# Third batch's routing moved ahead of the last two units' second norm, with their head scaling on ScalarE

### What does this kernel compute?

```python
x = layernorm(x + mamba(x))                      # scan with 16 states
x = layernorm(x + mlstm(x, ctx, ctx))            # 4 heads, each normalised to
                                                 # (h - mean) * rsqrt(var + eps) * outnorm_weight
logits = x @ gate_w                              # 8 experts, top 2 chosen, softmax gates
h = silu(x @ w1[e]) * (x @ w3[e])
x = layernorm(x + sum over the 2 chosen e of weight_e * (h @ w2[e]))
```

### What was edited?

VectorE no longer scales the heads of the last two units. It makes one small tensor of shifts per unit (`head_shift`), and ScalarE applies scale and shift, one instruction per tile and head (`heads_normed`). VectorE chooses the third batch's experts ahead of the head weights and places that batch ahead of `norm2_scale`. ScalarE takes that batch's exponential, and TensorE its ranks, earlier in their programs.

```diff
+        hshift = sb("hshift", NQ * H)
...
+            def heads_normed(u):
+                first, n = UNITS[u]
+                act.wait_ge(hshift_done, u - (B - 1) + 1)
+                for i in range(first, first + n):
+                    for h in range(H):
+                        m = i % NQ * H + h
+                        ins = act.activation(hbuf[:, i % NQ, h, :], tot[:, i // NQ % 2, i % NQ, h, 0:DH], ACT.Identity,
+                                             bias=hshift[:, m:m + 1], scale=rsy[:, m:m + 1])
+                ins.then_inc(heads_done, 1)
...
             norm2_turned(B - 2)
             for u in range(B - 1, len(UNITS)):
+                heads_normed(u)
+            router_exp(B - 2)
+            for u in range(B - 1, len(UNITS)):
                 norm2_apply(u)
             for u in range(B - 1, len(UNITS)):
                 norm2_turned(u)
-            router_exp(B - 2)
             router_exp(B - 1)
...
+            def head_shift(u):
+                first, n = UNITS[u]
+                part = slice(first % NQ * H, (first % NQ + n) * H)
+                dve.wait_ge(rs_done, head_asked[u])
+                dve.scalar_tensor_tensor(hshift[:, part], mv[:, part, 0], -1.0, rsy[:, part], ALU.mult,
+                                         ALU.mult).then_inc(hshift_done, 1)
...
             head_stats(B)
             for u in range(B - 1, len(UNITS)):
-                head_apply(u)
+                head_shift(u)
+            take_logits(B - 2)
+            route_first(B - 2)
+            route_second(B - 2)
+            route_gates(B - 2)
             for u in range(B - 1, len(UNITS)):
                 head_weights(u)
             for u in range(B - 1, len(UNITS)):
                 norm2_stats(u)
-            take_logits(B - 2)
-            route_first(B - 2)
+            route_place(B - 2)
             for u in range(B - 1, len(UNITS)):
                 norm2_scale(u)
-            route_second(B - 2)
-            route_gates(B - 2)
-            route_place(B - 2)
             first_rows()
...
             logits(B - 2)
+            ranks(B - 2)
             turn_norm2(B - 1)
-            ranks(B - 2)
             turn_norm2(B)
```

More of the change, by code:

```diff
@@ L428, in decoder_kernel @@
         var_done, rs_done = sem("var_done"), sem("rs_done")
-        scale2_done = sem("norm2_scale_done")
+        scale2_done, hshift_done = sem("norm2_scale_done"), sem("head_shift_done")
         picks_done, rexp_in, rexp_done, row_done, scattered, last_scattered = (sem(n) for n in (
```

### Where does the old version spend its time?

The page is one execution under the profiler, slowest core; times in us unless marked ns, Lnnn a source line. Parts: engine busy times, 40 slices in busy tenths (PEclk is TensorE's granted clock), DMA queues, the critical chain, the costliest instruction groups (busy, mean ns, idle before and its releaser), DMA issues.

```text
span 699.5 us, 13693 instructions
## 1 busy us (share of the span) xinstructions
PE 615.4 (88%) x3844; PEld 492.3 (70%) x3845; DVE 404.3 (58%) x1212; ACT 236.5 (34%) x467; POOL 281.9 (40%) x195
## 2 busy tenths in 40 slices
PE   5999999799799875488999999999999999999930
PEld 2655668586366654367888888888888888888830
DVE  2566488856748879867545445454454454544524
ACT  3544540002776551224223232232422323222204
POOL 7000020012264446666516738167381373751112
PEclk9999999799899988568999999999999999999995
DMA  8999409003000033232431331613326115111116
GB/s 281 317 335 334 131 1 225 18 0 144 38 1 2 30 127 154 102 111 61 166 71 30 97 129 30 210 30 106 119 33 207 30 30 195 30 30 31 31 22 233
DMA packets 53427, 74.78 MB, mean 107 GB/s; under 512 B 13328, under 2 KB 49552, under 8 KB 52112
## 3 DMA queue, kind: packets, MB, share of 16 engines
q1 hardware_dynamic: 41488, 60.58, 26.2%
q0 software_dynamic: 6864, 9.11, 7.4%
q10 hardware_dynamic: 5040, 4.66, 2.5%
HBM read 42.67 MB, written 31.67 MB: 106 GB/s over the span
## 4 chain that ended last, share of the span: by engine, by line
PE 69%; DVE 14%; POOL 5%; ACT 5%; issue 3%; DMA 2%; POOLq 0%; DVEq 0%; SPq 0%; ACTq 0%
PE bank L2166 27%; PE bank L2186 13%; PE bank L1747 7%; PE bank L1897 4%; PE bank L2176 4%; POOL experts_w L805 3%; PE bank L1757 2%; DVE region L1239 2%; DVE region L1237 1%; DVE small L1256 1%; PE bank L1788 1%; ACT region L1112 1%; PE bank L2121 1%; PE bank L2065 1%; PE bank L2046 1%
## 5 line engine op out<-in xcount | busy, mean ns | idle before, releaser
L2166 PE MATMUL bank<-experts_w,experts_x 128*128 (+1 forms) x864 | 216.3, 399 | 3.6 <-POOL experts_w L805 2.3
L2166 PEld LDWEIGHTS bank<-experts_w,experts_x 128*128 128x128 f32 x864 | 157.0, 188 | 37.1 <-issue 4.4
L1681 DVE TENSOR_TENSOR region<-region,bank 128x512 f32<-128x512 f32 x72 | 49.5, 687 | 160.0 <-ACT region L1063 160.0
L1063 ACT ACTIVATE region<-bank 128x512 f32<-128x512 f32 x72 | 43.0, 597 | 238.1 <-PE bank L2166 238.1
L2186 PE MATMUL bank<-experts_w 128*128 (+1 forms) x864 | 120.9, 290 | 1.9 <-DVE experts_w L1685 1.9
L818 POOL DMA_INDIRECT total<-region,rid x36 | 55.7, 1548 | 165.4 <-DVE region L1695 105.6
L2186 PEld LDWEIGHTS bank<-experts_w 128*128 128x128 f32 x864 | 107.8, 191 | 2.3 <-issue 2.1
L805 POOL TENSOR_TENSOR experts_w<-wstage,experts_w 128x3072 f32 x12 | 83.3, 6944 | 0.5
L686 POOL TENSOR_TENSOR small<-small 128x4 f32<-128x4 f32 (+4 forms) x18 | 24.6, 1370 | 106.3 <-DVE small L1248 87.5
L1747 PE MATMUL bank<-xcol,region 128*128 128x512 f32 x128 | 57.6, 607 | 8.9 <-DMA xcol<-in_xT 7.3
L1135 DVE SCALAR_TENSOR_TENSOR region<-bank,convw,region 128x511 f32<-128x511 f32 (+2 forms) x48 | 35.9, 748 | 37.2 <-ACT region L861 35.3
(11 more groups left out here) (339 smaller groups left out, 889.5 us busy)
## 6 DMA issues: line engine op xcount, KB each, us to landing
wstage<-in_w_exp SPq DMA_DIRECT2D x8, 3072.0 KB, 10.9
slots<-padrow SPq DMA_DIRECT2D x8, 2210.0 KB, 19.8
region<-slots ACTq DMA_DIRECT2D x35, 130.0 KB, 2.1
xcol<-in_xT SPq DMA_DIRECT2D x4, 512.0 KB, 7.6
xtok<-in_x SPq DMA_DIRECT2D x1, 2048.0 KB, 12.7
region<-in_ctxT SPq DMA_DIRECT2D x1, 2048.0 KB, 7.7
region<-in_ctx SPq DMA_DIRECT2D x4, 512.0 KB, 9.0
region<-total SPq DMA_DIRECT2D x4, 512.0 KB, 5.5
```

The lines of the kernel that those rows point to most:

```text
L1063: act.activation(gsil[:, u], bank[2 * u][:, :], ACT.Silu).then_inc(sil_done, 1)
L1681: dve.tensor_tensor(hmid[:, u], gsil[:, u], bank[2 * u + 1][:, :], ALU.mult).then_inc(mid_done, 1)
L2166: mm = pe.matmul(bank[2 * u + m][:, :], (xTh, xTl)[a][:, s, k, :], moving(off, w, m * KD * F + k * F + u * HALF, HALF), start=(k == 0 and ...
```

### How long did it take before?

| what | value |
|---|---|
| time of the profiled execution | 701.37 us |
| its span in the trace | 699.5 us |
| TensorE busy | 615.4 us (88%) |
| VectorE busy | 404.3 us (58%) |
| GpSimd busy | 281.9 us (40%) |
| ScalarE busy | 236.5 us (34%) |

### Faster or slower?

The kernel now needs 0.54% more time.

Over 18 runs of each kernel the changed one took 708.86 us (median) and the kernel before 704.77 us; the ratio is 1.0054, with a 95% interval of 1.0035 to 1.0072. So the change costs about 3.8 us by the ratio (2.5 to 5.1 by its interval); the two medians lie 4.1 us apart.

A forecast was written before the change was run, and what follows sets the result against it. VectorE was taken to set the pace where the change acts: 2.5 us of choosing plus 1.85 of placing less 0.55 saved make the scales, and all behind them, 3.8 us later. Forecast 710.0 us, range 704.0 to 713.5.

The forecast's parts named there:

- the later part of choosing: VectorE ahead of the second norm's scales: of 4.2 us of choosing, 1.7 stood there already and 2.5 us are new.
- 1.85 us (placing): VectorE: the third batch's placing, 297.43 to 299.27 before, moves ahead of the scales and adds 1.85 us.
- what VectorE saves by not scaling: VectorE is past its shifts at about 286.1 us, against past the scaling at 286.66; some 0.55 us come back.
- That the delay passes to the end: Behind the scales, the first block's load, the last logits and all that follows move back by the same 3.8 us.
- the strongest rival: The end hangs on GpSimd's scatters, which start with the earlier placing: 1.9 us less, 704.4 us; no separate chance given.
- ScalarE's part: ScalarE's 16 pieces at 338 ns, at most 5.4 us, should hide while VectorE chooses experts until about 290.3 us.
- the earlier placing buys nothing: Placing about 1.9 us earlier gains nothing: GpSimd scatters that batch only after the first block's load, itself 3.8 us later.

### Why was the prediction right, and which of its terms were off?

**The main cause.** The change made the kernel 3.8 us slower (ratio 1.0054, interval 1.0035 to 1.0072) because VectorE, which works in the order of its program, now chooses the third batch's experts and places that batch (works out where its rows go) ahead of the scales of the last two units' second norm; the two units are the last batch, cut in two. From the second batch's placing to those scales the trace has 19.76 us, against 16.29 before, 3.47 more, and from the same placing to the second expert block's first product 55.98 against 52.25, 3.73 more. Put back behind the scales, the second choice, the gates and the placing let the scales come forward by 2.18 us, and the kernel took 1.0023 times the time before (0.9999 to 1.0047); this interval overlaps with that of the change, and it is the trace that shows the 2.18 us.

**The sum of the delay.** The prediction added 2.5 us (the later part of choosing), added 1.85 us (placing) and took off 0.55 us (what VectorE saves by not scaling), 3.8 us in all. The traces have 2.42 us (4.15 us of choosing, of which 1.73 us, the first choice from 291.83 to 293.56 before, stood ahead already), 1.74 us, and 0.69 us saved (counted from the last copy of the second batch's placing, the choosing begins after 8.70 us, and the head weights began after 9.39 us before). That is 3.47 us. Each term was a little off. The old placing took 0.1 us more, in one step: the reduction behind its cast began 0.18 us after the cast (298.42 to 298.60), in the new place 0.08 us after it (301.00 to 301.08); why is not shown. Another 0.26 us came further on: the load of the first block took 2.65 us instead of 2.43, two groups of TensorE's products took 0.14 us longer, and some 0.1 us was saved elsewhere. So the agreement of the sum's 3.8 us with the measured 3.8 us is in part luck: the sum was 0.33 us too high for the scales, nearly as much came behind them, and the whole times, with 2.5 to 5.1 us, could not have told 3.5 from 3.8.

**That the delay passes to the end.** This held. The scales, the rows that ScalarE scales with them, the stores and the load behind them on SyncE's queue, the last logits, the fourth batch's routing and the tables form one line, and no wait of another engine in it absorbed the shift: from the scales to the second block's first product it is 35.96 us before and 36.22 now, and from there to the end 370.0 and 369.9. The load was issued 2.81 us after the scales in both kernels (293.56 to 296.37, and 301.76 to 304.57).

**The absolute time.** 710.0 us was forecast and 708.86 measured; the forecast stood on a median of three runs, 706.31 us, and 18 runs of the kernel before gave 704.77. The difference was forecast as 3.7 us and is 3.8. The range, 704.0 to 713.5 us, was made wide for the spread of single runs and would also have held the 704.4 us of the strongest rival, so that the time fell into it says little; the shift of the scales says more.

**ScalarE's part.** The prediction said that ScalarE's scaling would hide behind choosing, 16 pieces at 338 ns or at most 5.4 us. It took 5.41 us, and the head weights (VectorE's product with the output norm's weights) began without a wait. But the price was right by accident: 338 ns was the duration of a piece that takes its scale from a tensor; with a shift from a tensor too, a piece took 424 ns, and they overlapped, one every 333 ns. The Trainium skill, "ScalarE: Activation LUTs", section "What ACT_TABLE_LOAD costs", gives 186 ns + 0.833 ns per element for an instruction with immediate scale and bias, about 93 ns more per pointer operand, and an overlap of about 93 ns between neighbours; an estimate from that for 64 elements is 332 ns with one pointer operand, and 425 ns with two, the latter starting every 332 ns. Both rows agree, 338 and 424 ns, and so does the 333 ns.

What the prediction left out is that this move saves nothing by itself. With the heads on ScalarE and the old order of everything else, VectorE had too little to do, waited 3.18 us for ScalarE, the scales came 2.59 us later than before, and the kernel took 1.0047 times as long (1.0027 to 1.0068). So either half of the change delays the scales alone; together they overlap. With the changed order and the heads on VectorE again the scales came 4.26 us later, and two comparisons gave 1.0022 (1.0000 to 1.0044) and 1.0045 (1.0020 to 1.0070).

**GpSimd and the strongest rival.** The prediction said that the earlier placing buys nothing because GpSimd cannot scatter that batch before the first block is loaded, and named as the strongest way to the other side that the end hangs on those scatters. GpSimd did wait 7.14 us for that load, though the placing was done 2.27 us earlier than before (19.56 us after the second batch's, against 21.83). But the reason did not go far enough: with the load put ahead of the last stores, the scatters began as soon as the batch was placed, 5.9 us earlier, and GpSimd then waited 4.46 us for the fourth batch's placing; the kernel still took 1.0034 times as long as before (1.0005 to 1.0062). GpSimd waited for the fourth batch's placing in the changed kernel too, 0.73 us, so the scatters had time to spare with or without the load.

**What stays open.** The whole times resolve some 1.7 us (a quarter of a per cent). The ratios of all variants overlap with that of the change; what each part costs rests on the traces, one execution for each kernel and two for one of them. That the order with the heads on VectorE costs as much as the change as a whole rests on its two traces (the scales 4.26 us later in both, the second block 3.6 and 3.9) and on the second comparison. The first gave less. The two profiled executions of this kernel, 704.73 and 709.45 us, differ by 4.66 us already at the second batch's placing, which the edit does not touch, so the spread of single runs ahead of the change may have lowered the first ratio; this is not shown.

### What carries over to other kernels?

Work that fits into a wait of one engine is free only up to the length of the wait. Here moving the scaling made a wait of 3.18 us; 5.9 us of work (choosing 4.15, placing 1.74) now stand in and behind it, ahead of the scales that release the end, and 4.2 us of this had been hidden behind the scales before. Before moving work ahead on an engine that runs in order, find the instruction on it that releases the chain to the end, and count everything that now stands in front of it; then ask whether the work that comes out earlier is what anyone waits for.

### What did the runs show of the hardware that was not expected?

**The same products took different times with the clock that TensorE was granted, and nearly all by which the stretch behind the scales differs is this.** From the scales to the second block's first product the kernels took 34.93 to 36.73 us for the same matrix work. In each the granted clock goes from 0.50 (1.2 GHz) to 1.00 (2.4 GHz), down again, and up, at different places. Two groups of the first block's products stand in the line to the end: the first group ahead of the fourth batch's ranks in TensorE's program, for which VectorE waits, and the second, of 24 products, ahead of the second block. The first group in the kernel before, and then in the changed kernel with the second choice, the gates and the placing put back behind the scales:

```profile
302.60 5.19 PE L2112 MATMUL bank<-experts_w,experts_x 128*128 128x512 f32 x12
```

```profile
305.45 4.51 PE L2132 MATMUL bank<-experts_w,experts_x 128*128 128x512 f32 x12
```

VectorE's wait for the ranks behind it was 1.20 us in the one and 0.52 us in the other. For all kernels, each from one execution:

| kernel | first group, us (mean granted clock) | second group, us (clock) | scales to second block without both, us |
|---|---|---|---|
| before | 5.19 (0.54) | 4.77 (0.61) | 26.00 |
| changed | 5.27 (0.54) | 4.83 (0.60) | 26.12 |
| changed, placing put back behind the scales | 5.47 (0.50) | 5.07 (0.56) | 26.03 |
| changed, heads scaled by VectorE | 4.79 (0.60) | 4.55 (0.64) | 25.96 |
| the same, once more | 4.97 (0.57) | 4.66 (0.62) | 25.99 |
| before, heads scaled by ScalarE | 5.47 (0.50) | 5.17 (0.55) | 26.09 |
| changed, first block's load ahead of the last stores | 4.31 (0.67) | 5.46 (0.50) | 25.19 |
| changed, second choice, gates and placing put back behind the scales | 4.51 (0.64) | 4.39 (0.67) | 26.03 |

Without the two groups all kernels whose load stands behind the stores agree to 0.2 us, so what an edit of VectorE's order is worth is read at the scales. Half a microsecond more or less behind them is, in these traces, the clock; whether an edit moved the clock, or one execution differs from the next, is not shown (two executions of one kernel have 4.79 and 4.97 us in the first group).

**Part of the spread between runs of one kernel comes from the same clock, ahead of any change.** Sixteen transpositions in the kernel's first stage, which nothing here touches, took 1.80 us in the kernel before and 3.41 us in the changed one; the windows of the two traces over just these are:

```profile
52.15:53.95 1.80, 1.80 (x18) 1.76 (x18) 0.00 (x0) 1.13 (x3) 0.00 (x0) 1.00 1.09 335
```

```profile
53.02:56.43 3.41, 3.41 (x19) 3.41 (x18) 0.00 (x0) 1.76 (x3) 0.00 (x0) 0.51 1.10 336
```

The columns are the stretch, its length, busy time (and count) of TensorE, its weight loads, VectorE, ScalarE and GpSimd, the granted clock, the DMA engines' share and GB/s. The clock was granted in full in one execution and at half in the other, with TensorE busy throughout in both; that is 1.6 of the 4.7 us by which the two profiles differ at the last copy of the second batch's placing. It is no effect of the change: two executions of one kernel, the changed one with the heads scaled by VectorE, took 1.80 and 3.42 us for these transpositions, and reached that copy at 277.16 and 281.82 us. A difference between two single traces is therefore read from a mark right ahead of the change.
